# A graph layer and a mixture of experts in one kernel: the second expert product in three fp32r passes instead of plain fp32

## The edit

The down product of the sparse path now takes three fp32r products per 128-row cut: hidden hi times w2 hi, hi times w2 lo, lo times w2 hi. For that, GpSimd splits off w1 hi and w2 hi of experts 0 and 1 before the loop, ScalarE makes w1 hi and w2 hi of expert 2 before the loop and of e+3 in step e; VectorE makes w1 lo of e+2 and w2 lo of e+1 in step e, and the rest of the hidden layer. The hi parts rotate through four places, the w2 rests through two. Gelu writes in place and a second ScalarE copy rounds it to fp32r. The dense path is adapted and does not run.

```diff
+        w_hi_more = at2_r[:, 4 * D:4 * D + w1_len + w2_len]
-        hs = at2_flat[:, 4 * NP:4 * NP + 2 * KF * P].rearrange("p (b k t) -> p b k t", b=2, k=KF)
+        hs = at2_r[:, 4 * NP:4 * NP + 4 * KF * P].rearrange("p (b h k t) -> p b h k t", b=2, h=2, k=KF)
+        w2_lo_by = xnt_r[:, 0:2 * w2_len].rearrange("p (b n) -> p b n", b=2)
...
             for e in range(2):
-                nc.gpsimd.tensor_copy(w1_first[e], weights(e)[0]).then_inc(s_whi, 1)
+                for w, hi in zip(weights(e), weights_hi(e)):
+                    nc.gpsimd.tensor_copy(hi, w).then_inc(s_whi, 1)
...
+            def down_rest(e):
+                v.tensor_tensor(down_lo(e), weights(e)[1], weights_hi(e, W_HI + 1)[1].bitcast(F32), ALU.subtract).then_inc(s_wlo_down, 1)
...
-            for c in range(TC + 2):
+            for c in range(CH - 3):
...
-                if TC - 1 <= c <= TC:
-                    weight_rest_of(c - TC + 1, 0)
+                if c >= TC - 1:
+                    weight_rest_of(*divmod(c - TC + 1, 2))
...
-                for c in range(TC + 2, CH - 1):
-                    up_rest(c - TC)
-                    sum_rows(c)
+                sum_rows(CH - 3)
+                dve.wait_ge(s_whi_act, 2)
+                up_rest(2)
+                sum_rows(CH - 2)
...
                 for e in range(NE):
-                    if e + TC + 1 < NE:
-                        up_rest(e + TC + 1)
+                    if 1 <= e < NE - 2:
+                        dve.wait_ge(s_whi_act, 2 * (e + 1))
+                        up_rest(e + 2)
                     if e >= 1:
                         keep_results(e - 1)
+                    dve.wait_ge(s_hs_hi, e + 1)
+                    v.tensor_tensor(hs[:, e % 2, 1], hs_raw[:, :, 0:P], hs[:, e % 2, 0].bitcast(F32), ALU.subtract).then_inc(s_hs_lo, 1)
+                    if 1 <= e < NE - 1:
+                        down_rest(e + 1)
                     if e + 2 < NE:
                         gathered_rest(e + 2)
                     if e + 1 < NE:
                         sum_hidden(e + 1)
...
-                def first_part(e):
-                    nc.scalar.copy(w1_first[e], weights(e)[0]).then_inc(s_whi_act, 1)
+                def first_parts(e):
+
+                    if e >= W_HI + 1:
+                        act.wait_ge(s_down_sp, e - W_HI)
+                    for w, hi in zip(weights(e), weights_hi(e, W_HI + 1)):
+                        nc.scalar.copy(hi, w).then_inc(s_whi_act, 1)
...
-                for e in range(2, NE):
-                    first_part(e)
+                first_parts(2)
...
                     act.wait_ge(s_hs_sum, KF * (e + 1))
+                    nc.scalar.activation(hs_raw[:, :, 0:P], hs_raw[:, :, 0:P], ACT.Gelu).then_inc(s_gelu_sp, 1)
+                    act.wait_ge(s_gelu_sp, e + 1)
                     if e >= 2:
                         act.wait_ge(s_down_sp, e - 1)
-                    nc.scalar.activation(hs[:, e % 2], hs_raw[:, :, 0:P], ACT.Gelu).then_inc(s_hs, 1)
+                    nc.scalar.copy(hs[:, e % 2, 0], hs_raw[:, :, 0:P]).then_inc(s_hs_hi, 1)
                     q = e % TEAM * MORE
                     nc.scalar.activation(hs_tail[:, e // TEAM, :, q:q + MORE], hs_raw[:, :, P:], ACT.Gelu).then_inc(s_hs_tail, 1)
+                    if e + 3 < NE:
+                        first_parts(e + 3)
                     if e + 2 < NE:
                         keep_gathered(e + 2)
                     if e + 1 < NE:
...
                 def down_slots(e):
-                    pe.wait_ge(s_hs, e + 1)
+                    w2_hi = weights_hi(e, W_HI + 1)[1].rearrange("p (k n) -> p k n", k=KF)
+                    w2_lo = down_lo(e).rearrange("p (k n) -> p k n", k=KF)
+                    pe.wait_ge(s_hs_lo, e + 1)
                     if e >= 2:
+                        pe.wait_ge(s_wlo_down, e - 1)
                         pe.wait_ge(s_y, e - 1)
-                    for k in range(KF):
-                        last = mm(bank[4 + 2 * (e % 2)][:, 0:D], hs[:, e % 2, k], ew2[:, e, k], start=(k == 0),
-                                  stop=(k == KF - 1))
-                    last.then_inc(s_down_sp, 1)
+                    product(bank[4 + 2 * (e % 2)][:, 0:D], lambda h, k: hs[:, e % 2, h, k],
+                            lambda h, k: (w2_lo if h else w2_hi)[:, k], KF).then_inc(s_down_sp, 1)
```

More of the change, by code:

```diff
@@ L165, in gnn_moe @@
         w_hi = at_r[:, 0:W_HI * (w1_len + w2_len)].rearrange("p (b n) -> p b n", b=W_HI)
-        w1_first = [at_r[:, o * w1_len:(o + 1) * w1_len] for o in (0, 2, 1, 3, 4, 5)]
+        w_hi_more = at2_r[:, 4 * D:4 * D + w1_len + w2_len]
         hidden = at2_r[:, 0:4 * KF * T].rearrange("p (b h k t) -> p b h k t", b=2, h=2, k=KF)
@@ L234, in gnn_moe @@
             "p (g k t) -> p g k t", g=TEAMS, k=KF)
-        hs = at2_flat[:, 4 * NP:4 * NP + 2 * KF * P].rearrange("p (b k t) -> p b k t", b=2, k=KF)
-        w1_first += [xnt_r[:, o * w1_len:(o + 1) * w1_len] for o in range(2)]
+        hs = at2_r[:, 4 * NP:4 * NP + 4 * KF * P].rearrange("p (b h k t) -> p b h k t", b=2, h=2, k=KF)
+        w2_lo_by = xnt_r[:, 0:2 * w2_len].rearrange("p (b n) -> p b n", b=2)
         x2_more = at2_flat[:, 3 * NP:3 * NP + 2 * D].rearrange("p (b n) -> p b n", b=2)
@@ L423, in gnn_moe @@
         s_hs_sum = sem("s_hs_sum")
-        s_hs = sem("s_hs")
+        s_gelu_sp = sem("s_gelu_sp")
+        s_hs_hi = sem("s_hs_hi")
+        s_hs_lo = sem("s_hs_lo")
         s_down_sp = sem("s_down_sp")
@@ L434, in gnn_moe @@
         s_wlo_up = sem("s_wlo_up")
+        s_wlo_down = sem("s_wlo_down")
         s_slots = sem("s_slots")
@@ L489, in weights, with down_lo, weights_hi @@
             return [ew1[:, e].rearrange("p k n -> p (k n)"), ew2[:, e].rearrange("p k n -> p (k n)")]
-        def down_lo(e):
-            return ew2_r[:, e * w2_len:(e + 1) * w2_len]
+        def down_lo(e, in_place=False):
+            return ew2_r[:, e * w2_len:(e + 1) * w2_len] if in_place and e >= 2 else w2_lo_by[:, e % 2]
         def up_lo(e):
             return ew1_r[:, e * w1_len:(e + 1) * w1_len]
-        def weights_hi(e):
-            place = w_hi[:, e % W_HI]
+        def weights_hi(e, slots=W_HI):
+            place = w_hi[:, e % slots] if e % slots < W_HI else w_hi_more
             return [place[:, 0:w1_len], place[:, w1_len:]]
@@ L704, in _ @@
             with pool.If(dense != 0):
-                for e in range(2):
-                    nc.gpsimd.tensor_copy(weights_hi(e)[1], weights(e)[1]).then_inc(s_whi, 1)
                 for e in range(2, NE):
@@ L1047, in weight_rest_of @@
             def weight_rest_of(e, i):
-                dve.wait_ge(s_whi, 2 * i + e + 1 if e < 2 else 2 * (e + 1))
-                lo = down_lo(e) if i else up_lo(e)
+                dve.wait_ge(s_whi, 2 * (e + 1))
+                lo = down_lo(e, True) if i else up_lo(e)
                 v.tensor_tensor(lo, weights(e)[i], weights_hi(e)[i].bitcast(F32), ALU.subtract).then_inc(s_wlo, 1)
@@ L1058, in up_rest @@
             def up_rest(e):
-                dve.wait_ge(s_whi_act, e - 1)
-                v.tensor_tensor(up_lo(e), weights(e)[0], w1_first[e].bitcast(F32), ALU.subtract).then_inc(s_wlo_up, 1)
+                v.tensor_tensor(up_lo(e), weights(e)[0], weights_hi(e, W_HI + 1)[0].bitcast(F32), ALU.subtract).then_inc(s_wlo_up, 1)
+            def down_rest(e):
+                v.tensor_tensor(down_lo(e), weights(e)[1], weights_hi(e, W_HI + 1)[1].bitcast(F32), ALU.subtract).then_inc(s_wlo_down, 1)
             def hidden_rest(i):
@@ L1116, in sum_hidden @@
                     if e >= 1:
-                        dve.wait_ge(s_hs, e)
+                        dve.wait_ge(s_hs_hi, e)
+                        dve.wait_ge(s_hs_lo, e)
                         dve.wait_ge(s_hs_tail, e)
@@ L1150, in _ @@
             with dve.If(dense != 0):
-                for c in range(TC + 2, CH):
+                for c in range(CH - 3, CH):
                     sum_rows(c)
@@ L1162, in _ @@
                     tokens_rest(c)
-                for e in range(2):
-                    weight_rest_of(e, 1)
                 for k in range(KF):
@@ L1861, in up_slots @@
                 def up_slots(e):
-                    w1_hi = w1_first[e].rearrange("p (k n) -> p k n", k=KD)
+                    w1_hi = weights_hi(e, W_HI + 1)[0].rearrange("p (k n) -> p k n", k=KD)
                     if e < 2:
-                        pe.wait_ge(s_wlo, e + 1)
+                        pe.wait_ge(s_wlo, 2 * (e + 1))
                     else:
@@ L1928, in up @@
                     w1_hi = weights_hi(e)[0].rearrange("p (k n) -> p k n", k=KD)
-                    pe.wait_ge(s_wlo, max(4, 2 * (e + 1)))
+                    pe.wait_ge(s_wlo, 2 * (e + 1))
                     for m in range(KF):
@@ L1941, in _ @@
                     w2_hi = weights_hi(e)[1].rearrange("p (k n) -> p k n", k=KF)
-                    w2_lo = down_lo(e).rearrange("p (k n) -> p k n", k=KF)
```

(1 more changed line is left out.)

## What the kernel has to compute

```python
T = 512; NUM_EXPERTS = 8; TOP_K = 2          # w1 (8, 512, 256), w2 (8, 256, 512), float32
...
order = jnp.argsort(flat_ids)
bin_ids = flat_ids[order]
token_ids = order // TOP_K
xg = x_flat[token_ids]
y = jnp.zeros_like(xg)
for e in range(NUM_EXPERTS):
    h = jax.nn.gelu(xg @ w1[e], approximate=False)
    y = jnp.where((bin_ids == e)[:, None], h @ w2[e], y)
w = expert_weights.reshape(-1)[order][:, None]
out = jnp.zeros((T, hs), x.dtype).at[token_ids].add(w * y)
```

## The kernel as it stood

| | |
|---|---|
| time, median of 3 runs | 164.8 us (164.72 to 165.2) |
| profiled execution | 164.8 us, span 163.1 us |
| busy: TensorE matmul, VectorE, ScalarE, GpSimd | 146.3, 119.6, 82.6, 34.9 us |
| 126 to 132 us of the span: TensorE, VectorE, ScalarE | 6.00, 4.48, 2.85 us busy of 6.00 |
| L1875, up, 320 columns x4 in the chain | 0.62 us |
| L1111, L1121 VectorE, mean of one | 282, 318 ns |
| ScalarE: L1402, L1407, L1418, L1439, L1441, mean of one | 375, 280, 317, 418, 240 ns |
| granted TensorE clock, 108 to 156 us | 1.00 |

### Its profile

How to read it: one execution, slowest core, us unless ns; L and a number is a source line. 1 busy time by engine, 2 the same in 40 slices (tenths; PEclk the granted TensorE clock), 3 DMA queues, 4 the chain that set the end, 5 groups by cost and what they waited for, 6 DMA issues and landing times.

```text
span 163.1 us, 3502 instructions
## 1 busy us (share of the span) xinstructions
PE 146.3 (90%) x1130; PEld 96.7 (59%) x1133; DVE 119.6 (73%) x300; ACT 82.6 (51%) x210; POOL 34.9 (21%) x55
## 2 busy tenths in 40 slices
PE   2978899999999999999999999998999999999800
PEld 1436677878889855746844445543777873777100
DVE  1899999999999969898567758899567745443300
ACT  3268667777777785302421615995354333533100
POOL 7310000000000000000000600047700876173650
PEclk9999999999999999999999999999999999999995
DMA  3999999999000000000000000424698598547585
GB/s 89 264 380 288 275 373 371 367 368 312 17 0 4 2 4 4 2 0 4 0 0 0 0 4 0 171 88 129 201 326 310 112 196 191 72 53 91 78 115 64
DMA packets 15354, 21.71 MB, mean 133 GB/s; under 512 B 2942, under 2 KB 7808, under 8 KB 15332
## 3 DMA queue, kind: packets, MB, share of 16 engines
q1 hardware_dynamic: 12994, 16.02, 29.3%
q0 software_dynamic: 2240, 5.24, 17.7%
q10 hardware_dynamic: 98, 0.17, 0.3%
HBM read 15.19 MB, written 6.23 MB: 131 GB/s over the span
## 4 chain that ended last, share of the span: by engine, by line
PE 61%; DVE 19%; issue 5%; POOL 4%; DMA 4%; ACT 1%; POOLq 1%; DVEq 0%
DVE ring L749 11%; PE bank L1670 10%; PE bank L1549 10%; PE bank L1887 7%; PE bank L1875 6%; PE bank L1524 4%; PE bank L1878 4%; DMA ring<-x_rows,from_i 2%; PE bank L1848 2%; POOL ring L656 2%; PE bank L1470 2%; PE bank L1808 2%; PE bank L1514 2%; DVE stats L1085 2%; DVE x_sb L1079 2%
## 5 line engine op out<-in xcount | busy, mean ns | idle before, releaser
L1549 PE MATMUL bank<-ring 128*128 128x110 bf16 x324 | 30.0, 222 | 3.7 <-DVE ring L749 2.3
L749 DVE TENSOR_TENSOR ring<-iota_slots,lo 128x1024 bf16<-128x1024 f16 (+1 forms) x41 | 27.4, 669 | 0.0
L1549 PEld LDWEIGHTS bank<-ring 128*128 128x128 bf16 x324 | 19.7, 98 | 11.6 <-issue 5.9
L1261 ACT CAST at<-bank 128x400 f32 (+1 forms) x41 | 20.6, 502 | 7.5 <-PE bank L1555 6.6
L749 DVE TENSOR_TENSOR ring<-iota_dst,key 128x880 bf16<-128x880 f16 (+1 forms) x41 | 24.4, 595 | 0.0
L653 POOL CAST at_r<-ew 128x1024 fp32r<-128x1024 f32 x2 | 2.6, 1328 | 82.6 <-PE bank L1799 82.6
L667 POOL DMA_INDIRECT out<-at,to_i x10 | 15.7, 1572 | 20.7 <-DMA out<-x_sb 8.0
L1782 PE MATMUL bank<-wd3t_sb,at 128*128 128x512 f32 x40 | 17.7, 592 | 0.0
L1670 PE MATMUL bank<-at,ring 128*128 128x512 bf16 (+1 forms) x89 | 16.8, 343 | 0.1
L656 POOL DMA_INDIRECT ring<-x_rows,from_i x10 | 11.4, 1135 | 17.3 <-DMA x_rows<-at 14.5
L1887 PE MATMUL bank<-ew,at 128*128 128x512 f32 x32 | 14.9, 594 | 0.0
(11 more groups left out here) (223 smaller groups left out, 246.5 us busy)
## 6 DMA issues: line engine op xcount, KB each, us to landing
ew<-in_w SPq DMA_DIRECT2D x16, 512.0 KB, 9.5
x_sb<-in_x SPq DMA_DIRECT2D x9, 256.0 KB, 5.4
out<-x_sb SPq DMA_DIRECT2D x9, 256.0 KB, 4.1
wd3t_sb<-in_Wd3T SPq DMA_DIRECT2D x1, 512.0 KB, 4.8
x_rows<-xn SPq DMA_DIRECT2D x1, 512.0 KB, 2.8
x_rows<-at SPq DMA_DIRECT2D x1, 512.0 KB, 2.8
w1t_sb<-in_W1T SPq DMA_DIRECT2D x1, 256.0 KB, 5.0
bd_sb<-in_bd SPq DMA_DIRECT2D x1, 256.0 KB, 4.1
```

The source lines that it names most:

```text
L749: last = v.tensor_tensor(hot[:, slot, 0:tiles].rearrange("p t (n a) -> p t n a", a=2), lanes[:, 0:n].rearrange("p (n a) -> p n a", a=2).un ...
L1261: nc.scalar.copy(at[:, :, bass.ds(column, wide)], bank[j][:, 0:CH * wide].rearrange("p (c n) -> p c n", c=CH)).then_inc(s_placed, 1)
L1549: last = mm(to, hot_src[:, j, t], hot_dst[:, j, t], start=(t == 0 and not ends), stop=(first and t == tiles - 1), skip_group_check=not ends)
```

## Forecast, written ahead of the run

The prediction took VectorE to bound the changed loop: a first step of 5.1 us and five of 5.3 put expert 6's result near 154.8, the closing chain unchanged, so the end moves 3.5 us to 168.3 us (range 166.4 to 170.2).

## Measured

New time over old: 1.0115, so slower.

The changed kernel takes 167.19 us (median of four executions, 166.57 to 167.39), the kernel before 164.99 us. Over all thirteen executions of the changed kernel on record (166.45 to 167.39) the median is 166.83 us, and the ratio of 1.0115 (95% interval 1.009 to 1.014), 1.2% slower, goes with that figure. The profiled execution took 167.29 us, near the upper end, with a span of 165.5 us against 163.1: the profiles differ by 2.4 us where the medians differ by about 1.85.

A forecast was written before the change was run, and what follows sets the result against it.

The forecast's parts named there:

- TensorE sets the pace before the change: Expert loop of the kernel before: TensorE is the limit, successive downs start 4.3 us apart, VectorE and ScalarE have slack.
- the other side: Faster case: VectorE's and ScalarE's added work fits in their waits, eight downs save 0.4 us each, 161.7 us; chance 0.08.
- Size of down: Down product per expert on TensorE: six fp32r matmuls of 0.22 us replace two fp32 ones, 1.72 to about 1.35 us.
- VectorE takes over with 5.3 us a step: Expert loop after the change: VectorE replaces TensorE as pace setter, 5.3 us for each of five steps with both subtractions.
- the sum of VectorE's durations: VectorE's work per expert in the loop: 2.35 us of other work plus 2.44 and 0.35, 5.1 us back to back.
- the 0.2 us of small waits: Small waits on VectorE in a loop step, raising its 5.1 us to 5.3 us.
- ScalarE's 4.6 us: ScalarE's total per expert in the loop after the change, 4.6 us, said to be tied into VectorE's cycle.
- First step 5.1 us: First loop step, from the first hidden sum: grows from 3.5 to about 5.1 us, ScalarE casting before copying gathered rows.
- Closing part unchanged: After expert 6's result: its scatter-add, then the tails' add 5.9 us after that result, does not shrink.
- The work ahead of the loop only changes places: Before the loop: five subtractions before the ninth row sum in both kernels, work only moved.

## Afterwards

### Why the prediction was right on direction and range, and which of its steps were wrong

The forecast was slower, 168.3 us (166.4 to 170.2); measured were 167.19 us in four executions and 166.83 over all thirteen, after 164.99. The main cause of the loss: splitting both operands of the down product for fp32r put a second ScalarE copy and a rest of the hidden layer (0.41 and 0.42 us) and a w2 cast and a w2 rest (1.04 and 1.22 us) per expert into rounds of waits between ScalarE and VectorE, which became longer than the old step (4.32 us before, 4.65 after). The 0.31 us that TensorE gained per down product lay beside these rounds and bought nothing in an ordinary step (from one expert's hidden sum to the next one's): with all the work for the splits left out it was again 4.32 us. The first step of the loop, where the casts stand ahead of the gathered rows, lost most (3.52 to 4.65 us), and the last expert's way to its result grew from 3.57 to 4.27 us. Leaving out the hidden layer's copy and rest alone took the kernel from 166.83 to 164.73 us, leaving out the w2 casts and rests alone to 165.42, all of it to 163.89.

- **TensorE sets the pace before the change: wrong.** The chain of the kernel before shows nearly only matmuls, and the prediction took that for a limit of TensorE. Leaving out half of every down, 0.86 us of TensorE work per expert, left the ordinary step at 4.32 us; the step with the tails lost 0.88 us (6.27 to 5.39) and the one before it 0.21. TensorE's own work was close behind, an estimated 4.2 us a step. What closes the step is up (about 2.3 us with its entry), the first transposes, ScalarE's copies, VectorE's rests and sum; down fitted into the last four. It did not spoil the forecast, since no gain was counted for TensorE, but the forecast of the other side, 161.7 us, leaned on it: with all the work for splitting w2 and the hidden layer left out of the loop the kernel stood at 163.89 us.
- **Size of down: near.** 1.35 us was forecast, 1.41 measured, from 1.72.
- **VectorE takes over with 5.3 us a step: too large, and not VectorE's.** The step is 4.65 us, and ScalarE's round sets it; VectorE's own is 4.59. The term mis-sized is the sum of VectorE's durations: 5.16 us of spans lie within 4.64 us, as each instruction starts some 0.08 us before the one ahead has ended; the 0.2 us of small waits added to it were not there either. The rest of the hidden layer, put at 0.35 us, took 0.42. With the w2 rests left out, ScalarE's round kept 4.65 us; with the w2 casts left out, VectorE's kept 4.59. ScalarE's 4.6 us, which the prediction took for its work, is 3.99 us of work and 0.66 of waiting for VectorE's sum. It took both w2 parts gone, or both parts of the hidden layer, to come down to 4.32. The sum of expert 7 ended at 150.56 us of the span, not 153.8.
- **First step 5.1 us: 4.65.** That the casts ahead of the gathered rows lengthen it was right (3.52 us before); without the w2 cast it is 3.70.
- **Closing part unchanged: wrong, and to the other side.** The prediction moved the end with the result of expert 6 and kept 5.9 us from there to the last add. That result came only 0.69 us later (152.00 after 151.31, forecast 154.8), but the last add 7.55 us behind it. The last expert's own path to its result grew from 3.57 to 4.27 us, and the add of expert 6 landed later, for a reason that stays open (below). An overestimate of 2.8 us in the loop and 1.6 us missed behind it left the 1.2 us between 3.5 forecast and 2.3 measured in the profiles. That the time fell into the range is in part luck: with the loop's 0.69 us and an unchanged closing part the same reckoning would have given 165.5 us, below the range.
- **The work ahead of the loop only changes places: right.** The first hidden sum ended at 118.82 us against 119.20; over the profiles of the eight kernels measured it ended between 118.82 and 119.39.

### What to carry to other kernels

A chain of waits made of one engine's work does not prove that this engine is the limit: a second round through other engines may end just before it. To see whether a shorter instruction pays, leave part of it out and look at the step, not at the chain. Where two engines' rounds are nearly equal, here 4.65 and 4.59 us, taking work off one of them brings next to nothing. And when short back-to-back VectorE instructions are added up, take the distance between starts from the timeline, not the sum of durations. An operand split for a faster matmul costs copies and rests, and in the last expert, where nothing runs beside them, those of the hidden layer cost 1.3 us (4.27 us from the last sum to the last result, 2.95 without them).

### What the runs showed of the hardware that was not expected

GpSimd took longer to issue an indirect DMA when the issue began while VectorE was making the rest of a weight, a subtraction of 128x1024 elements. Groups of 119 to 150 us, first the kernel before, then the changed one, then the changed one without the w2 rests:

```profile
L667 POOL DMA_INDIRECT out<-at,to_i x7 | 11.1, 1581 | 16.3 <-DMA out<-x_sb 8.0 <-ACT at L1425 3.8 <-DVE at L1129 3.8
```

```profile
L672 POOL DMA_INDIRECT out<-at,to_i x7 | 14.9, 2123 | 12.8 <-DVE at L1135 9.4 <-issue 1.8 <-ACT at L1439 1.7
```

```profile
L672 POOL DMA_INDIRECT out<-at,to_i x7 | 11.3, 1615 | 16.3 <-DMA out<-x_sb 8.4 <-DVE at L1135 5.1 <-ACT at L1437 2.2
```

The mean issue went from 1.58 to 2.12 us and back to 1.62 with the subtractions gone; with the casts gone and the subtractions kept it stayed at 2.06; without the hidden layer's split, where they coincide less, it was 1.78. Issue by issue the moment counts. In the changed kernel the issue at 130.42 us began 0.95 us before a w2 subtraction ended and took 2.43 us; the one at 149.03 began 1.06 us before and took 2.49; the one at 145.91 began 0.37 us before and took 1.80. In all eight kernels, issues of an add that began clear of such a subtraction took 1.55 to 1.62 us. That includes one of the kernel before, at 126.52, although a w1 subtraction ran through most of it, from 126.95 us on. The Trainium skill, "GPSIMD Engine Reference", section "Specifications", says that GpSimd's SBUF interfaces are shared with VectorE, with contention for VectorE instructions that have two SBUF inputs. The subtractions read both inputs from SBUF, and the trace agrees for an issue that begins while one runs. It was mostly off the path of the step: with the w2 subtractions left out the kernel took 166.64 us, inside the spread of the changed kernel (166.45 to 167.39).

The add of expert 6 took 6.5 us from issue to landing in the changed kernel; the last add of the same run took 4.8. From the issue of the one to the issue of the last add, which waits for it, 5.16 us passed before, 6.76 in the changed kernel, 5.13 without the hidden split and 6.18 without the w2 split. What lengthens it is open: no run separated it from the moment at which the neighbouring add is issued. That was 1.86 us behind where the wait was about 5.1, 2.83 behind in the others of these, and 2.16 behind, with a wait of 5.90, in the kernel before with half of its down.
